# A four-layer graph network on one core: the order of the first loads and of the set-up ahead of the adjacency loop

## Chip, cores and metric

One core of one Trainium2 chip runs the program. The metric is the device time of one execution in microseconds. Three timed runs of the kernel before gave 1767.42, 1767.92 and 1768.36 us; the profile was taken from one further execution of 1763.75 us, whose first to last instruction span 1761.4 us.

## What is computed

3125 nodes with 128 features each, 100000 edges sorted by dst, one of four types an edge. Four layers, each on the normalised and rectified x, and each added to x:

```
edge_index = jnp.stack([src, dst])
deg = jnp.maximum(jax.ops.segment_sum(jnp.ones(dst.shape, jnp.float32), dst, num_segments=3125), 1.0)
h = jnp.maximum(_layernorm(x, axis=-1), 0.0)
x = x + _L0_gnn_ref(h, edge_index, ...)          # two mean convolutions, 128 -> 256 -> 128
h = jnp.maximum(_layernorm(x, axis=-1), 0.0)
x = x + _L1_gnn_ref(h, src, dst, edge_type_4, ...)  # three gated steps, messages by edge type
h = jnp.maximum(_layernorm(x, axis=-1), 0.0)
x = x + _L2_gnn_ref(h, edge_index, ...)          # two convolutions with self loops, scaled by degree
h = jnp.maximum(_layernorm(x, axis=-1), 0.0)
x = x + _L3_gnn_ref(h, L3_gnn_W, L3_gnn_b, deg, deg, src, dst)
```

## The kernel before

Engines are programmed apart, in one block each (SyncE, GpSimd, TensorE, ScalarE, VectorE), and meet by semaphores only; each engine runs its instructions in the order in which its block issues them. That order, and the order of DMA issues on each engine's queue, is all there is to set the order of the work.

The sums over edges are done by matmuls with an adjacency matrix of edge counts. The kernel makes it first: the nodes are cut into 98 groups of 32, and for each group TensorE multiplies one-hot tiles of the edges' sources and destinations, ScalarE copies the counts to a stage, and SyncE writes the stage to DRAM (`columns`, L521, L903, L260). VectorE makes the one-hot tiles for it from `keys` (L1188 to L1198), one group after the other, and this loop of 98 groups starts with the first L1188. The first layer's first sum is done inside the loop, with `op`, which holds the normalised and rectified x as a high and a low half-width part. After the loop the remaining sums read the adjacency back by pieces (L622).

This change lies ahead of the loop. What happens there:

- *Edges.* SyncE loads dst, src and the types as [125 rows, 800] (L243, L245). VectorE packs an edge into 32 bits (L1028 to L1031), and SyncE writes the packed edges and a pad to DRAM (L249, L250; semaphore `packed_out`).
- *Heads.* The first dst of each of the 125 rows (`hcol`) is spread over TensorE as a diagonal (L1018, L434) and compared with the starts of the 1568 two-node windows (L1021, L1023): this gives, for each window, the row of dst in which it starts (`rowidx`).
- *Rows and windows.* The windows come in WG = 14 sets of 112. For set w, GpSimd gathers the 112 rows by index (`row_of`, L367), VectorE counts in each how many entries lie ahead of the window (L1130, L1132, `startidx`), and GpSimd gathers 128 packed edges from there (L378). The rows have four buffers, so set w + 4 is gathered after window w.
- *Layernorm of x.* VectorE makes the statistics of three blocks after each count (`first_norm`, L1038), then variances (L1044 to L1049), ScalarE the roots (L838), and VectorE normalises into `hn` (L1061) in two halves.
- *Weights.* ScalarE issues all weight and bias loads and those of x (L789 to L817), which fill the first 34 us of its instructions. TensorE transposes the weights (L444, L451), ScalarE copies them (L822, L825). VectorE spreads a bias (`weights_ready(5)`, L1096 to L1100), TensorE makes bias rows and four weight products (L456 to L467), ScalarE copies them (L828, L831, `mw`), VectorE and TensorE make norms of them (`weights_ready(8)`, L1105 to L1110, L471), ScalarE their root (L867).
- *Codes and keys.* In two halves (8 and 6 sets) VectorE splits the packed edges into six code tiles (L1145 to L1163), TensorE transposes them by four sets (L479, 24 quads in two banks), and ScalarE copies each quad to `keys` or `kw` (L874).
- *First operand.* VectorE counts valid edges (L1166), makes the high part of `op` (L1168, L1169) and the low part (L1070), waits for the last key, clears three small tiles (L1177) and enters the loop.

## Time and profile before

| | |
|---|---|
| median of three timed runs | 1767.92 us |
| profiled execution, its own time | 1763.75 us |
| its span, first to last instruction | 1761.4 us |
| TensorE busy | 1595.4 us (91%) |
| VectorE busy | 602.9 us (34%) |
| ScalarE busy | 361.8 us (21%) |
| first instruction of the adjacency loop | at 99.82 us |
| loop, with its tail | 99.82 to 376 us |

The shares are averages over the whole span, and stages differ: in the loop VectorE is busy for most of the time, after it TensorE is. Ahead of the loop each engine waits in turn. The views used below are the timeline (instructions in order of time, with the idle time of the engine ahead of each and what ended it), the busy time in given stretches, and the DMA queues in given stretches: q1 is SyncE's queue (edges, packed write), q10 is ScalarE's (x, weights), q0 is GpSimd's (gathers of rows and windows). Shares there are of all 16 DMA engines.

### The profile page before, as it was taken

Reading aid. Unit: us, or ns where it says so; the run is one execution under the profiler, and the core shown is the slowest. Engines: PE = TensorE matmul, PEld = TensorE weight load, DVE = VectorE, ACT = ScalarE, POOL = GpSimd, SP = SyncE. Lnnn points to the kernel's source line nnn. Section 1 sums busy time; section 2 is a strip of 40 time slices with the busy share of each in tenths; the row PEclk is TensorE's granted clock in tenths of the full one; section 3 lists DMA queues with packets and bytes.
Section 4 is the critical chain, followed back from the end, with each engine's and each line's share of the span. In section 5 each row is a group of like instructions: output and inputs, shape, how many; then the busy total and the mean of one; then the engine's idle time right before and its main releaser. Section 6 shows DMA issues by size and latency. Waiting matters only on the chain.

```text
span 1761.4 us, 25296 instructions
## 1 busy us (share of the span) xinstructions
PE 1595.4 (91%) x9228; PEld 958.5 (54%) x9228; DVE 602.9 (34%) x1258; ACT 361.8 (21%) x532; POOL 28.1 (2%) x39
## 2 busy tenths in 40 slices
PE   1369999989969999999999999999999998899797
PEld 0258888885635555555555555455555556455444
DVE  3899999854482000001000000200000005224422
ACT  0366666641031111111000000200000001110000
POOL 2300000000000000000000000000000000000000
PEclk9679999989989999999999999999999999899899
DMA  6235555552423333332433333233333320233322
GB/s 161 80 91 146 148 150 150 140 161 99 168 71 127 127 127 130 130 131 99 164 130 130 130 130 129 99 131 126 126 125 124 125 91 1 81 148 113 116 102 98
DMA packets 131985, 213.86 MB, mean 121 GB/s; under 512 B 59140, under 2 KB 115195, under 8 KB 117583
## 3 DMA queue, kind: packets, MB, share of 16 engines
q1 hardware_dynamic: 124848, 203.93, 34.0%
q0 software_dynamic: 1568, 5.82, 1.1%
q10 hardware_dynamic: 5502, 3.19, 0.8%
q8 instruction: 46, 0.75, 0.2%
q14 instruction: 21, 0.16, 0.0%
HBM read 170.77 MB, written 42.14 MB: 121 GB/s over the span
## 4 chain that ended last, share of the span: by engine, by line
PE 78%; DVE 11%; issue 7%; ACTq 2%; DVEq 1%; ACT 1%; DMA 0%
PE ps L622 59%; PE ps L730 4%; PE ps L521 3%; DVE hr L1061 1%; DVE ring L1188 1%; PE ps L493 1%; ACTq L796 1%; DVE ring L1198 1%; PE ps L740 1%; PE ps L739 1%; PE ps L736 1%; PE ps L734 1%; PE ps L735 1%; PE ps L738 1%; DVE bst L1038 1%
## 5 line engine op out<-in xcount | busy, mean ns | idle before, releaser
L622 PE MATMUL ps<-ring,op 128*128 128x448 fp8e4 x5488 | 1047.5, 354 | 16.3 <-DVE op L1070 12.7
L622 PEld LDWEIGHTS ps<-ring,op 128*128 128x128 f16 x5488 | 537.8, 98 | 526.7 <-issue 19.4
L1443 DVE TENSOR_TENSOR tmp<-ps,T 128x448 f32<-128x448 f32 x21 | 13.1, 625 | 752.0 <-PE ps L730 752.0
L521 PE MATMUL ps<-ring 128*128 128x104 f16 x1568 | 164.3, 273 | 27.1 <-DVE ring L1198 23.6
L521 PEld LDWEIGHTS ps<-ring 128*128 128x128 f16 x1568 | 142.5, 114 | 45.1 <-DVE ring L1198 36.8
L967 ACT ACTIVATE tmp<-ps 128x448 f32<-128x448 f32 x84 | 45.5, 541 | 547.3 <-PE ps L622 547.2
L1190 DVE TENSOR_TENSOR ring<-iota,tmp 128x2048 f16<-128x2048 f16 x98 | 119.5, 1219 | 8.8 <-PE ps L521 8.8
L1198 DVE TENSOR_TENSOR ring<-ring,T 128x1664 f16<-128x1664 f16 x98 | 100.5, 1025 | 13.7 <-DVE ring L1193 1.9
L903 ACT ACTIVATE ring<-ps 128x832 uint16<-128x832 f32 x98 | 79.6, 864 | 37.9 <-PE ps L521 37.5
L903 ACT ACTIVATE hr<-ps 128x832 uint16<-128x832 f32 x98 | 79.7, 865 | 36.7 <-PE ps L521 36.3
L971 ACT ACTIVATE tmp<-ps,brz 128x448 f32<-128x448 f32 x21 | 13.3, 634 | 271.6 <-PE ps L738 271.6
L730 PE MATMUL ps<-tmp,WT 128*128 128x448 f32 x168 | 66.6, 539 | 0.0
L730 PEld LDWEIGHTS ps<-tmp,WT 128*128 128x128 f32 x168 | 31.9, 190 | 25.3 <-issue 23.4
L493 PE MATMUL ps<-ring,op 128*128 128x224 fp8e4 x350 | 41.4, 258 | 0.0
L493 PE MATMUL ps<-hr,op 128*128 128x224 fp8e4 x350 | 40.5, 259 | 0.2 <-ACT hr L903 0.2
L1188 DVE TENSOR_TENSOR ring<-iota,tmp 128x416 f16<-128x416 f16 x98 | 36.1, 369 | 0.3 <-DVE hr L1177 0.3
L838 ACT ACTIVATE st<-st,epsc 128x12 f32<-128x12 f32 (+1 forms) x8 | 2.4, 305 | 160.6 <-DVE st L1049 160.6
L1445 DVE SCALAR_TENSOR_TENSOR tmp<-ps,bcol,tmp 128x448 f32<-128x448 f32 x21 | 14.4, 684 | 61.4 <-ACT tmp L971 61.4
L421 PE MATMUL ps<-ident,hr 128*128 128x128 f32 x50 | 12.5, 425 | 24.8 <-DVE hr L1061 15.7
L493 PEld LDWEIGHTS ps<-hr,op 128*128 128x128 f16 x350 | 31.5, 99 | 0.5 <-ACT hr L903 0.5
L493 PEld LDWEIGHTS ps<-ring,op 128*128 128x128 f16 x350 | 31.3, 100 | 0.0
L1061 DVE TENSOR_SCALAR hr<-x_nm,st 128x128 f32<-128x128 f32 x100 | 26.4, 341 | 0.3
(240 smaller groups left out, 1014.0 us busy)
## 6 DMA issues: line engine op xcount, KB each, us to landing
ring<-adjacency SPq DMA_DIRECT2D x112, 1400.0 KB, 6.0
adjacency<-ring SPq DMA_DIRECT2D x49, 384.0 KB, 2.7
adjacency<-hr SPq DMA_DIRECT2D x49, 384.0 KB, 2.7
adjacency<-ring SPq DMA_DIRECT2D x98, 8.0 KB, 2.3
adjacency<-hr SPq DMA_DIRECT2D x98, 8.0 KB, 2.3
out<-x_nm SPq DMA_DIRECT2D x1, 1536.0 KB
T<-in_dst SPq DMA_DIRECT2D x1, 390.6 KB
T<-in_src SPq DMA_DIRECT2D x1, 390.6 KB
```

The source lines that it names most:

```text
L493: t = mm(ps[:, bank, 0:HC2].rearrange("p (g d) -> p g d", d=GD), op[:, b, r, :], staged[side][:, UNTYPED, b], start=(b == 0 and r == 0), s ...
L521: t = mm(ps[:, q * 2 + w % QW // 4, at:at + OC].rearrange("p (k c two) -> p k c two", k=KM, two=2), ohp[:, s, w, :], oho[:, s, w, :, :, :] ...
L622: t = mm(ps[:, bank, 0:CH].rearrange("p (g d) -> p g d", d=GD), op[:, b, r, :], ring8[:, slot, b], start=(b == 0 and r == 0), stop=(b == HB))
L730: t = mm(ps[:, 2, 0:CH], WT[:, ET + k, :], tmp[:, k, :], start=(k == 0), stop=(k == KT - 1))
L734: mm(ps[:, 3, 0:CH], WT[:, HH + 0, :], hc, start=True, stop=False)
L735: mm(ps[:, 4, 0:CH], WT[:, HH + 1, :], hc, start=True, stop=False)
L903: A(stage16[s][:, :, QW * q:QW * (q + 1)], src, ACT.Copy).then_inc(S("stage_ready"), 1)
L967: A(tmp[:, k, :], ps[:, k % 2, 0:CH], ACT.Copy).then_inc(S("ty_sum"), 1)
L1061: t = v.tensor_scalar(hn[:, b, :], x_nm[:, b, :], st[:, 0, b:b + 1], st[:, 3, b:b + 1], ALU.subtract, ALU.mult)
L1188: v.tensor_tensor(ohh[:, s], pairs(HC), key(KH, HC), ALU.is_equal).then_inc(S("oh_h"), 1)
L1190: v.tensor_tensor(ohp[:, s].rearrange("p w (c two) -> p w c two", two=2), pairs(P), key(KP, P), ALU.is_equal)
L1198: v.tensor_tensor(oho[:, s], wide_h, wide_k, ALU.mult).then_inc(S("oh_ready"), 1)
```

## The change

1. ScalarE waits for the packed write before it issues any load; then it issues the seven loads of the weights that are transposed, then x and the last block of x, then the rest.
2. The heads are compared on the 125 rows with the starts of all 1568 windows, in half width (`starts16`, from a new iota on GpSimd), and 14 products with a column of ones count them.
3. The rows have seven buffers (RB), three of them in the half of `hr` that is free by then.
4. VectorE does the first nine counts alone, and the statistics by five blocks at the last five counts; the spread of the bias moves to the last count, the weights' norms behind all codes. Normalising moves between the two halves of the codes.
5. ScalarE makes the high part of the first operand from `hn`, between the key copies of the two halves; the weights' root comes last, and TensorE waits for it ahead of the loop.
6. VectorE calls the general path (taken when a flag is 0; it is 1 here) once more, ahead of the first product.

The core of the diff, with "..." where lines are left out:

```diff
+RB = 7
...
+        starts = T[0:ER, 2 * NP:2 * NP + NW].bitcast(I32)
+        starts16, below = (T[0:ER, NP:2 * NP].bitcast(F16)[:, i * NW:(i + 1) * NW] for i in range(2))
...
+        rows_i += [row[0:WP, i * EC:(i + 1) * EC].bitcast(I32) for i in range(RB - 4)]
...
+            g.iota(starts, [[WD, NW]], base=0, channel_multiplier=0).then_inc(S("starts"), 1)
...
-            for w in range(4):
+            for w in range(RB):
                 row_of(w)
...
-                if w + 4 < WG:
-                    row_of(w + 4)
+                if w + RB < WG:
+                    row_of(w + RB)
...
-            pe.wait_ge(S("heads"), 1)
-            pe.wait_ge(S("ones"), 1)
-            mm(ps[:, 0, 0:ER], ones[0:ER, :], hdiag[:, :], start=True, stop=True).then_inc(S("heads_mm"), 1)
+            pe.wait_ge(S("below"), 1)
+            for g in range(WG):
+                t = mm(ps[0:WP, 0, g:g + 1], below[:, g * WP:(g + 1) * WP], ones16[0:ER, 0:1], start=True, stop=True)
+            t.then_inc(S("below_mm"), 1)
...
+            pe.wait_ge(S("norms"), 1)
+            mm(ps[:, 1, 0:4], ones[:, :], bound[:, 0:4], start=True, stop=True).then_inc(S("norms_mm"), 1)
             pe.wait_ge(S("keys"), len(KEY_QUADS))
+            pe.wait_ge(S("bounds"), 1)
...
-            act.dma_start(x_nm[:, 0:NB - 1, :], a["x"][0:(NB - 1) * P, :].rearrange("(b p) d -> p b d", p=P)).then_inc(S("x_in"), 16)
+            act.wait_ge(S("packed_out"), 32)
...
             act.dma_start(raww[:, 13, :], a["L3_gnn_W"]).then_inc(S("raw_in"), 16)
+            act.dma_start(x_nm[:, 0:NB - 1, :], a["x"][0:(NB - 1) * P, :].rearrange("(b p) d -> p b d", p=P)).then_inc(S("x_in"), 16)
+            act.wait_ge(S("x_pad"), 1)
+            act.dma_start(x_nm[0:NLAST, NB - 1, :], a["x"][(NB - 1) * P:N, :]).then_inc(S("x_in"), 16)
...
-                for h, (lo, hi) in enumerate(HALVES if name != "l0" else ()):
+                for h, (lo, hi) in enumerate(HALVES):
                     act.wait_ge(S("ln_ln"), n + h)
                     t = A(op[:, lo:min(hi, HB), 0, :], hn[:, lo:min(hi, HB), :], ACT.Relu)
...
-            layernorm("l0", after_roots=weight_norms)
-            for q, (half, kq, g0) in enumerate(KEY_QUADS):
...
+            layernorm("l0", after_roots=lambda: copy_keys(0))
+            copy_keys(1)
+            weight_norms()
...
-            v.tensor_scalar(hdiag[:, :], ident[0:ER, 0:ER], hcol[:, :], None, ALU.mult).then_inc(S("heads"), 1)
-            dve.wait_ge(S("heads_mm"), 1)
...
+            v.tensor_scalar(below, starts16, hcol[:, :], None, ALU.is_gt).then_inc(S("below"), 1)
+            dve.wait_ge(S("below_mm"), 1)
+            link(v.tensor_scalar(small[0:WP, 1, :], ps[0:WP, 0, 0:WG], -1.0, 0.0, ALU.add, ALU.max))
...
-                if w == 5:
+                if w == 13:
                     dve.wait_ge(S("wt_copied"), 4)
...
-                if w == 8:
+                if w == 14:
                     dve.wait_ge(S("mw"), 1)
...
-                if w == 0:
+                if w == 9:
                     dve.wait_ge(S("x_in"), 32)
-                if w < 9:
-                    statistics(3 * w, min(3 * w + 3, NB))
-                if w == 9:
+                if w >= 9:
+                    statistics(5 * w - 45, 5 * w - 40)
+                if w == 13:
                     for lo, hi in HALVES:
                         variance(lo, hi)
...
+                if h == 0:
+                    for n, (lo, hi) in enumerate(HALVES):
+                        dve.wait_ge(S("ln_std"), n + 1)
+                        link(v.reciprocal(st[:, 3, lo:hi], st[:, 2, lo:hi]))
+                        normalise(lo, hi).then_inc(S("ln_ln"), 1)
+
+            weights_ready(14)
...
-            v.tensor_scalar(op[:, 0:HB, 0, :], hn[:, 0:HB, :], 0.0, None, ALU.max).then_inc(S("ln_high"), 1)
-            v.tensor_scalar(op[0:HP, HB, 0, :], hn[0:HP, HB, :], 0.0, None, ALU.max).then_inc(S("ln_high"), 1)
-            dve.wait_ge(S("ln_high"), 2)
-            for lo, hi in HALVES:
+            for h, (lo, hi) in enumerate(HALVES):
+                dve.wait_ge(S("ln_high"), h + 1)
                 relu_low(lo, hi).then_inc(S("ln_op"), 1)
...
+            general("l0a")
             product(0, lambda b0, n, p3: scaled_sum(b0, n, hn, rdeg_nm, p3, hT))
```

How instructions stand on an engine is shown at two places; the words in brackets are the semaphores waited for, and the changed kernel's lines are numbered a few higher.

ScalarE's first issues, before (`hr` holds the weights that are transposed, `wl` and `wr` are two that are not):

```order
L789 DMA x_nm<-in_x 128x24x128
L796 DMA hr<-in_L_gnn_W_et 128x128
L796 DMA hr<-in_L_gnn_W_et 128x3x128
L796 DMA hr<-in_L_gnn_W_ih 128x3x128
L796 DMA hr<-in_L_gnn_W_hh 128x3x128
L796 DMA hr<-in_L_gnn_i_w 128x256
L797 DMA hr<-in_L_gnn_j_w 128x128
L798 DMA hr<-in_L_gnn_W 128x128
L799 DMA wl<-in_L_gnn_W_l 128x256
L800 DMA wr<-in_L_gnn_W_r 128x256
```


and now:

```order
L801 DMA hr<-in_L_gnn_W_et 128x128 [waits packed_out]
L801 DMA hr<-in_L_gnn_W_et 128x3x128
L801 DMA hr<-in_L_gnn_W_ih 128x3x128
L801 DMA hr<-in_L_gnn_W_hh 128x3x128
L801 DMA hr<-in_L_gnn_i_w 128x256
L802 DMA hr<-in_L_gnn_j_w 128x128
L803 DMA hr<-in_L_gnn_W 128x128
L804 DMA x_nm<-in_x 128x24x128
L806 DMA x_nm<-in_x 53x128 [waits x_pad]
L807 DMA wl<-in_L_gnn_W_l 128x256
L808 DMA wr<-in_L_gnn_W_r 128x256
```


The first weight load carries the wait for the packed write, and everything behind it on this engine starts after it. x and its last block stand between the two kinds of weights; the last block stood behind the biases.

VectorE at its first counts (L1130, of gathered rows) and statistics (L1038, of x), before:

```order
L1033 CAST iota<-iota_i 128x128 [waits consts]
L1130 TENSOR_SCALAR T,small<-ring,wbase 112x800 [waits row_in0]
L1132 SCALAR_TENSOR_TENSOR small_i<-small 112x1 [waits dve_chain]
L1038 BN_STATS bst<-x_nm 128x6 [waits x_in]
L1038 BN_STATS bst<-x_nm 128x6 x2
L1130 TENSOR_SCALAR T,small<-ring,wbase 112x800 [waits row_in1,dve_chain]
L1132 SCALAR_TENSOR_TENSOR small_i<-small 112x1 [waits dve_chain]
L1038 BN_STATS bst<-x_nm 128x6 x3
L1130 TENSOR_SCALAR T,small<-ring,wbase 112x800 [waits row_in2,dve_chain]
L1132 SCALAR_TENSOR_TENSOR small_i<-small 112x1 [waits dve_chain]
```


and now, at the ninth to eleventh count (L1136; statistics are L1049):

```order
L1136 TENSOR_SCALAR T,small<-ring,wbase 112x800 [waits row_in1]
L1138 SCALAR_TENSOR_TENSOR small_i<-small 112x1 [waits dve_chain]
L1136 TENSOR_SCALAR T,small<-ring,wbase 112x800 [waits row_in2]
L1138 SCALAR_TENSOR_TENSOR small_i<-small 112x1 [waits dve_chain]
L1049 BN_STATS bst<-x_nm 128x6 [waits x_in]
L1049 BN_STATS bst<-x_nm 128x6 x4
L1136 TENSOR_SCALAR T,small<-ring,wbase 112x800 [waits row_in3,dve_chain]
L1138 SCALAR_TENSOR_TENSOR small_i<-small 112x1 [waits dve_chain]
L1049 BN_STATS bst<-x_nm 128x6 x5
```


The wait for x stood behind the first count and stands behind the tenth. The ten counts ahead of it wait for their rows alone.

## Rows read from the trace of the kernel before

**Rows 1.** Windows: us; busy PE, PEld, DVE, ACT, POOL; clock; DMA share; GB/s.

```profile
73.35:99.82 26.47, 10.97 (x84) 6.63 (x84) 24.86 (x47) 18.71 (x24) 1.19 (x2) 0.50 0.02 5
99.82:376.00 276.18, 253.62 (x2471) 226.22 (x2472) 251.00 (x491) 181.67 (x249) 0.00 (x0) 0.99 0.53 145
```

**Rows 2.** Timeline, edges and packing: start, length, engine, line, what [idle <-releaser].

```profile
7.58 0.15 DVE L1017 CAST hcol<-T 125x1 f32<-125x1 int32 x1 [5.20 <-DMA T<-in_dst]
15.04 0.94 POOL L367 DMA_INDIRECT ring<-in_dst,small_i  x1 [0.31 <-issue]
23.09 0.58 DVE L1028 TENSOR_SCALAR T<-T 125x800 int32<-125x800 int32 x1 [9.74 <-DMA T<-in_edge_type]
...
26.36 0.26 SPq L249 DMA_DIRECT2D packed_edges<-T  x1
...
34.59 0.94 POOL L378 DMA_INDIRECT ring<-packed_edges,small_i  x1 [16.14 <-DMA packed_edges<-pad_i]
```

**Rows 3.** DMA queues, 4 to 4.25 us, edges' queue: packets, MB, share.

```profile
q1 hardware_dynamic: 10, 0.03, 31.5%
```

**Rows 4.** DMA queues, 4 to 12 us, ScalarE's queue (x).

```profile
q10 hardware_dynamic: 627, 1.26, 68.7%
```

**Rows 5.** DMA queues, 20 to 21 us: GpSimd's gathers and ScalarE's queue.

```profile
q0 software_dynamic: 56, 0.26, 97.0%
...
q10 hardware_dynamic: 10, 0.00, 2.2%
```

**Rows 6.** DMA queues, 44 to 48 us, GpSimd's gathers.

```profile
q0 software_dynamic: 160, 0.66, 59.4%
```

**Rows 7.** Timeline, ScalarE's issues and the first use of x.

```profile
1.73 10.79 ACTq L796 DMA_DIRECT2D hr<-in_L_gnn_W_et  x2
...
22.75 0.45 ACTq L799 DMA_DIRECT2D wl<-in_L_gnn_W_l  x1
...
33.88 0.26 ACTq L817 DMA_DIRECT2D x_nm<-in_x  x1
...
37.06 0.68 DVE L1038 BATCH_NORM_STATS2 bst<-x_nm 128x6 f32<-128x128 f32 x3 [9.43 <-DMA x_nm<-in_x]
...
37.27 0.87 ACT L822 ACTIVATE WT<-ps 128x512 f32<-128x512 f32 x2 [0.72 <-PE ps L444]
```

**Rows 8.** Timeline, weights' products, counts, variances and normalising.

```profile
47.14 0.56 DVE L1096 TENSOR_TENSOR WT<-WT 128x384 f32<-128x384 f32 x1
...
48.24 2.04 PE L456 MATMUL ps<-brow,ones 1*128 1x512 f32 x2 [9.15 <-DVE tmp L1100]
...
56.14 0.60 ACT L831 ACTIVATE mw<-ps 128x512 f32<-128x512 f32 x1 [1.86 <-PE ps L467]
...
56.76 1.28 ACT L838 ACT_TABLE_LOAD   x1
...
58.81 1.05 DVE L1130 TENSOR_SCALAR_CACHE_REDUCE T<-ring,wbase 112x800 f32<-112x800 int32 x1
...
61.76 1.04 DVE L1130 TENSOR_SCALAR_CACHE_REDUCE T<-ring,wbase 112x800 f32<-112x800 int32 x1
...
63.18 3.17 DVE L1061 TENSOR_SCALAR hr<-x_nm,st 128x128 f32<-128x128 f32 x12
```

**Rows 9.** Timeline, key copies, second half's codes, first operand's parts.

```profile
79.43 7.22 ACT L874 ACTIVATE T<-ps 128x896 f16<-128x896 f32 x8 [0.35 <-PE ps L479]
...
83.18 0.56 DVE L1145 COPY ring<-ring 112x768 int16<-112x768 int16 x1
...
93.29 1.76 DVE L1168 TENSOR_SCALAR op<-hr 128x3072 f16<-128x3072 f32 x1
...
95.22 3.92 DVE L1070 SCALAR_TENSOR_TENSOR op<-hr,op 128x1536 f16<-128x1536 f32 x4
```

**Rows 10.** Groups by form on ScalarE: count | busy us, mean ns | idle.

```profile
L843 ACT ACTIVATE op<-hr 128x1536 f16<-128x1536 f32 x6 | 8.9, 1483 | 16.1 <-DVE hr L1061 16.1
```

**Rows 11.** Timeline, VectorE between degrees and the first product.

```profile
396.47 0.16 DVE L1289 TENSOR_TENSOR brz<-bcol 128x2 f32<-128x2 f32 x1 [0.56 <-DVE st L1280]
```

More of the change, by code:

```diff
@@ L365, in row_of @@
             def row_of(w):
[L367 removed]
+                pool.indirect_dma_start(out=rows_i[w % RB], out_offset=None, in_=a["dst"].rearrange("(r c) -> r c", c=EC),
                                         in_offset=bass.IndirectOffsetOnAxis(ap=small_i[0:WP, 0, w:w + 1], axis=0)
[L369 removed]
+                                        ).then_inc(S(f"row_in{w % RB}"), 16)
             pool.wait_ge(S("rowidx"), 1)
[L372 removed]
+            for w in range(RB):
                 row_of(w)
@@ L468, in _ @@
             t.then_inc(S("mw_mm"), 1)
-            pe.wait_ge(S("norms"), 1)
-            mm(ps[:, 1, 0:4], ones[:, :], bound[:, 0:4], start=True, stop=True).then_inc(S("norms_mm"), 1)
             for q, (half, kq, g0) in enumerate(KEY_QUADS):
@@ L831, in _, with copy_keys @@
             A(mw[:, :, :].rearrange("p a b -> p (a b)"), ps[:, 2, 0:4 * D], ACT.Copy).then_inc(S("mw"), 1)
+            def copy_keys(half):
+                for q, (h, kq, g0) in enumerate(KEY_QUADS):
+                    if h != half:
+                        continue
+                    n = min(4, WG - g0)
+                    act.wait_ge(S("keys_t"), q + 1)
+                    to = keys[:, kq, g0 * WP:(g0 + n) * WP, :] if kq < KU else kw[:, g0 * WP:(g0 + n) * WP, kq - KU, :]
+                    A(to, ps[:, 5 + q % 2, 0:n * WP].unsqueeze(2).broadcast_to([P, n * WP, 2]), ACT.Copy).then_inc(S("keys"), 1)
             def layernorm(name, after_roots=None):
```

28 lines of the change are left out of this document (5 added, 23 removed).

## Prediction

> **What bounds the kernel now.** I read the busy time by stretch first. From 99.82 us on, the loop that builds the adjacency keeps VectorE busy for 251.0 of 276.2 us, 91% [rows 1]. The change touches nothing in it and, but for one conditional, nothing behind it. So the loop and all that follows move as one block, and the question is when the loop begins. In the 26.5 us ahead of it VectorE is busy for 24.9 and the DMA engines for 2% of the time: by then it is a chain of VectorE work [rows 1].
>
> The timeline before that shows where the chain is late. dst reaches its first reader at 7.58 us, the other two edge arrays only at 23.09; packing ends at 26.36, and GpSimd's first window gather starts at 34.59, when the packed write has landed [rows 2]. The DMA windows say why the edges are slow: the edge queue moves 10 packets in 0.25 us and holds 31.5% of the engines, which is five of sixteen [rows 3]. While x is loaded beside it, x takes 68.7% [rows 4]. Later the row gathers hold up to 97% and leave the queue of ScalarE 2.2% [rows 5]. So the transfers compete, and the change orders them anew.
>
> **The change part by part.** I follow the chain to the loop's first instruction. "X" is the time at which x, its last block too, reaches VectorE; it was 37.06 [rows 7].
>
> *Edges alone.* The three loads are 375 rows of 3200 B. At 40 packets a us [rows 3] they need 9.4 us instead of the 20 they took; from a start at 2 to 3 us and 1 us to the reader that is about 13.3, 10 us earlier than 23.09 (dst, a third of it, was read at 7.58, so data start by 3.5). It cannot be less, since five engines were already full. Packing keeps its 3.27 us (23.09 to 26.36), so the write is issued at 16.6. It took 8.2 us [rows 2]. Alone it would need 3.1 us at the edges' rate and about 3.2 us from issue to reader, as the last block of x did [rows 7], 6.3 in all; but seven row gathers (2.5 MB, where there were four) now run at the same time, and may hold it for 3 us more than before, 11. I take 9: it lands at 25.7, between 23 and 28, where it was 34.59.
>
> *Heads by products.* From hcol at 7.58 to the second row gather at 15.04, so 6.1 to the first at a pace of 1.25 [rows 2]: of this a compare and a sum over 1750 columns go; a compare of 1568 half-wide values and 14 one-column products come. Between nothing and 4 us is saved; I take 3, so the gathers start near 10. On the end it is worth nothing: the cover is the packed write, which every window gather still awaits. Without that cover it would be worth its 3 us.
>
> *Seven buffers.* GpSimd issues a gather every 1.25 us when nothing stops it (0.94 and a gap of 0.31 [rows 2]). After 25.7 it alternates 7 windows and 7 rows, until 43, and the last row lands near 46. VectorE's counts are no longer late for it.
>
> *Weights, then x, after the packed write.* This is the price. By their shapes 0.92 MB of weights and 1.57 MB of x used to start at 0.8 us; now their data start at about 27.9 (2.2 us after the issue, an estimate within the 3.2 that x's last block took to its reader [rows 7]). x moved 1.26 MB in 8 us at 68.7% [rows 4], 0.229 MB a us of whole engines; 2.49 MB want 10.9 us of them. Beside it the gathers, at just this pace, held 59.4% [rows 6]. What they leave until 46 us is 41% of 18.1 us, 7.4; the other 3.5, at some 90%, take 3.9. x is in at 49.9. ScalarE could issue nothing behind x until x was nearly through (10.79 us for two issues [rows 7]), so the last block of x, which needs 3.2 us, comes 2.2 us after: **X = 52.1**. Ends: if nothing shared the engines, 27.9 + 10.9 + 2.2 = 41; if the gathers left nothing, as at 20 us [rows 5], 46 + 10.9 + 2.2 = 59. I take 52 because the row nearest in pace is that of [rows 6].
>
> The gathers' packets are 4.6 KB (0.26 MB in 56) and those of x 2.0 KB [rows 4, 5]. The Trainium skill (DMA: Bandwidth & Descriptors, section "Queues, rings and completion order") says that an engine takes turns between its queues packet by packet, which would give x 30% and not 41%. By that rule X is 54 and the time 1770.6; the packet counts of [rows 5], 56 to 10, are not equal turns, so I stay with the measured shares.
>
> *From X to the loop.* Two chains run side by side, and the second starts late because ScalarE has 21 issues left behind x.
> - VectorE waits for x at the tenth row. Then 5 statistics (3 took 0.68 [rows 7]) and four times a count (1.2) with 5 more, and the variances (a count and they took 2.95 [rows 8]): 12.2 us. ScalarE begins the last block's issue at X - 3.2, its other 21 issues took 11.1 us (22.75 to 33.88), and the weights' copies were through 4.0 after that (38.14) [rows 7]: X + 12.2 as well. So no wait is added by them, but none is to spare. Bias columns, 1.0 [rows 8]: X + 13.2.
> - The first half's codes, 9.8 (73.35 to 83.18 [rows 1, 9]): X + 23.0. The roots must be there by then. TensorE needs 7.9 us from the bias columns to ScalarE's copy of the products, which takes 0.6; a table load of 1.28 and two roots of 0.3 follow [rows 8]: X + 23.6. VectorE waits 0.6 us.
> - Normalising, 12 blocks in 3.17, so 7.0 with the reciprocals [rows 8]; the second half's codes and the valid count, 10.1 (83.18 to 93.29); the weights' norms, 2.0 (56.74 to 58.81 [rows 8]); the low parts, 3.9. VectorE could go on at X + 46.6.
> - ScalarE: 12 key copies at 0.9 [rows 9], the two high parts at 1.48 with 0.29 for the rest [rows 10], then the other 12 copies. All 24 were 18.7 us busy [rows 1], so those are 7.9, and 1.7 of small waits: 23.6 + 10.8 + 3.3 + 9.6 = X + 47.3.
>
> VectorE waits for the last key 0.7 us, clears three tiles (0.6), and the loop begins at **X + 48** = 100.1, where it was 99.82: 0.3 later. The queue order matters: ScalarE's high parts stand ahead of the second half's keys, so they delay the chain by their 3.3 us.
>
> VectorE's own high part took 1.76 and 0.2 [rows 9], less than ScalarE's 3.3. The Trainium skill (ScalarE: Activation LUTs, section "Rules for kernel authors") advises VectorE for relu. By that rule, with the work left on VectorE, its chain would be X + 48.6 and the loop 1.3 us later, 1769.8; here the rows speak for the move, since VectorE has the fuller queue.
>
> *Small ones.* VectorE also gets one conditional for the general path, not taken, just ahead of the first product: between nothing and 0.56, the longest gap at such a place [rows 11]; I take 0.3. The norms' product and its root move behind the keys and end before VectorE's low parts do; TensorE's new wait for the root is covered by the 2.7 us in which VectorE makes the first operands. The casts of the new compare lie ahead of dst's arrival.
>
> **Sum.** 0.3 + 0.3 = 0.6 us on the profiled execution: 1763.75 becomes 1764.4. The runs' median is 4.2 above that execution, so the forecast is **1768.5**. A measurement of this kernel can tell 0.2%, 3.5 us, from no change.
>
> **The rivals.**
> - *x comes early* (faster). If ScalarE's queue takes its share ahead of the gathers, as it did beside the edges with 68.7% [rows 4], X is near 45, the loop begins at 93 and the time is 1761.4; at the floor of 41 it is 1757.4. It decides from X under 48. For it: the gathers' rows are not needed for the end and could well be the ones that wait. Against it: [rows 5], and 2.49 MB in 15 us would want three quarters of all engines.
> - *The gathers starve x* (slower). With the share of [rows 5], X is 57 and the loop at 105: 1773.4, at the end of 59 1775.4. It decides from X over 55. For it: row gathers in flight together took nearly everything at 20 us. Against: at the alternating pace they held 59%.
> - *The write is not early* (it does not do what it says). If seven gathers keep the packed write until 31, ScalarE starts 5 us later and the time is 1773.8. For it: the write uses the same five engines as the edges; against: most of the gathers' data are through by 22.
>
> **How the numbers follow.** The forecast's case, X from 48 to 55, has 0.47; early x 0.27; starved x 0.19; the late write 0.07. The first is within 0.2%, so same 0.47, faster 0.27, slower 0.26. The range leaves out about 0.1 on each side: from 1760, inside the early case, to 1775, near the end of the starved one. The likeliest case alone is 1764.4 to 1771.4.
>
> **What would show it.** The first window gather at 24 to 28; the first statistics at 52 after a wait of over 10 us for x; no further wait of VectorE over 1 us up to the first loop operand at 100; the loop as long as before, 276 us. A first statistics instruction before 48 or after 55 makes the forecast wrong, and so would a chain from there that is not 46 to 50 us long.

## The result, and the profile after

The changed kernel took 1757.74 us, the median of five runs (1755.74 to 1763.76), beside 1768.36 for the kernel before on the same chip: a ratio of 0.9945, 95% interval 0.9925 to 0.9965. It is faster by 10.6 us, where no change was forecast, and 2.3 us under the range. Two later batches of the same kernel, run among the experiments, gave ratios of 0.9952 (0.9938 to 0.9966) and 0.9956 (0.9940 to 0.9971); over all 18 runs its median is 1760.8 us, just inside the range, and they lie between 1754.55 and 1766.21. That spread is part of the story.

The first profile is of the fastest of the first five runs: 1755.74 us, with a span of 1753.9. Its timeline, with start, length, engine, line, operation and in brackets the idle time ahead and what ended it:

```profile
6.24 0.15 DVE L1032 CAST hcol<-T 125x1 f32<-125x1 int32 x1 [1.86 <-DMA T<-in_dst]
9.28 1.08 POOL L370 DMA_INDIRECT ring<-in_dst,small_i  x1 [4.76 <-DVE small_i L1036]
12.96 0.58 DVE L1039 TENSOR_SCALAR T<-T 125x800 int32<-125x800 int32 x1 [3.97 <-DMA T<-in_edge_type]
16.23 0.26 SPq L251 DMA_DIRECT2D packed_edges<-T  x1
24.02 0.92 ACTq L801 DMA_DIRECT2D hr<-in_L_gnn_W_et  x2
24.77 0.93 POOL L381 DMA_INDIRECT ring<-packed_edges,small_i  x1 [6.31 <-DMA packed_edges<-pad_i]
28.64 3.94 ACTq L806 DMA_DIRECT2D x_nm<-in_x  x1
31.52 1.05 DVE L1136 TENSOR_SCALAR_CACHE_REDUCE T<-ring,wbase 112x800 f32<-112x800 int32 x1 [4.70 <-DMA ring<-in_dst,small_i]
37.74 1.05 DVE L1136 TENSOR_SCALAR_CACHE_REDUCE T<-ring,wbase 112x800 f32<-112x800 int32 x1 [4.97 <-DMA ring<-in_dst,small_i]
44.75 1.06 DVE L1049 BATCH_NORM_STATS2 bst<-x_nm 128x6 f32<-128x128 f32 x5 [3.23 <-DMA x_nm<-in_x]
57.54 0.69 DVE L1151 COPY ring<-ring 112x1024 int16<-112x1024 int16 x1
78.00 2.87 ACT L859 ACTIVATE op<-hr 128x1536 f16<-128x1536 f32 x2
91.58 0.37 DVE L1198 TENSOR_TENSOR ring<-iota,tmp 128x416 f16<-128x416 f16 x1 [0.29 <-DVE hr L1187]
```

Against [rows 2], the edges are in 10.1 us earlier (12.96 for 23.09) and the first window gather starts 9.8 us earlier. x is first used 7.7 us later than in [rows 7], at 44.75, and the loop still starts 8.2 us earlier, at 91.58 where it was 99.82. From the first window gather to the codes, VectorE's three longest waits are for something that comes by DMA: 4.70 and 4.97 us for rows, 3.23 for x.

The same stretches as in [rows 1], by busy time:

```profile
24.00:44.75 20.75, 1.94 (x8) 1.57 (x8) 5.97 (x16) 0.16 (x1) 15.10 (x17) 1.00 0.95 252
44.75:57.54 12.79, 2.63 (x10) 1.86 (x10) 12.23 (x52) 3.84 (x6) 4.48 (x5) 1.00 0.48 104
57.54:91.58 34.04, 18.69 (x114) 12.57 (x114) 31.54 (x77) 24.54 (x34) 0.00 (x0) 0.66 0.00 1
91.58:367.80 276.22, 253.92 (x2482) 227.43 (x2483) 251.58 (x494) 182.18 (x250) 0.00 (x0) 0.99 0.53 145
```

From 24 us to x the DMA engines are 95% full and VectorE is busy for 6.0 of 20.8 us; from x to the loop it is the other way round, with VectorE busy for 43.8 of 46.8 us. So the transfers set X, and VectorE's work behind X sets the loop.

The DMA queues show what x met. From 32 to 34 us:

```profile
q10 hardware_dynamic: 281, 0.58, 104.6%
q0 software_dynamic: 2, 0.01, 2.2%
```

and from 36 to 40 us:

```profile
q0 software_dynamic: 180, 0.65, 62.0%
q10 hardware_dynamic: 215, 0.39, 45.3%
```

For two microseconds ScalarE's queue had everything, the mirror image of [rows 5]; then the gathers took 62%, near the 59.4% of [rows 6], and ScalarE's queue fell to about 0.1 MB a us.

### The profile page after: what moved, and what is told of

The parts are those of the page before. It is cut to its first block, busy times and chain, and to the rows that moved or that the text cites. A ratio compares the mean times of both kernels' runs of the same rounds, so it can differ in the third digit from the quotient of the medians.

```text
span 1753.9 us, 25318 instructions
## 1 busy us (share of the span) xinstructions
PE 1595.1 (91%) x9240; PEld 957.9 (55%) x9240; DVE 598.5 (34%) x1255; ACT 364.3 (21%) x535; POOL 30.5 (2%) x40
## 3 DMA queue, kind: packets, MB, share of 16 engines
q1 hardware_dynamic: 124848, 203.93, 34.1%
q0 software_dynamic: 1568, 5.82, 1.2%
## 4 chain that ended last, share of the span: by engine, by line
PE 78%; DVE 10%; issue 7%; DMA 2%; DVEq 1%; ACT 1%; ACTq 0%; SPq 0%
PE ps L627 60%; PE ps L735 4%; PE ps L526 3%; DVE hr L1072 2%; DVE ring L1198 1%; DVE ring L1208 1%; PE ps L498 1%; DVE bst L1049 1%; DMA x_nm<-in_x 1%; PE ps L745 1%; PE ps L741 1%; PE ps L743 1%; PE ps L739 1%; PE ps L744 1%; PE ps L740 1%
## 5 line engine op out<-in xcount | busy, mean ns | idle before, releaser
L984 ACT ACTIVATE tmp<-ps,brz 128x448 f32<-128x448 f32 x21 | 13.3, 635 | 271.5 <-PE ps L743 271.5
L448 PE MATMUL ps<-ident,hr 128*128 128x128 f32 x14 | 3.5, 427 | 42.1 <-DMA hr<-in_L_gnn_W 23.7
L498 PE MATMUL ps<-ring,op 128*128 128x224 fp8e4 x350 | 41.4, 258 | 0.0
L424 PE MATMUL ps<-ident,hr 128*128 128x128 f32 x50 | 12.7, 427 | 24.8 <-DVE hr L1072 15.7
```

The source lines that it names most:

```text
L498: t = mm(ps[:, bank, 0:HC2].rearrange("p (g d) -> p g d", d=GD), op[:, b, r, :], staged[side][:, UNTYPED, b], start=(b == 0 and r == 0), s ...
```

## The same kernels profiled again

One profile each turned out to be too little, so two later runs of the changed kernel and one of the kernel before carry a profile of their own.

> The changed kernel itself once more, on the chip of the other three: the start of the loop in its profile says how far that of one profile (91.6 us) can be trusted. If transfers that compete fall differently from run to run, x is first used 1 to 4 us from 44.8 and the loop starts as far from 91.6; if not, both come within 0.5 us. The time is 1756 to 1760 us either way.

> The changed kernel a third time, on the chip of the kernel before: its first profile had x at 44.8 and the loop at 91.6 us (1755.7 us), its second x at 50.9 and the loop at 97.7 us (1761.3 us). If the packed write, which shares the engines with the row gathers, lands now early and now late, and moves all behind it, x less the first window's gather is 20 to 23 us in this profile too, and the distance from x to the loop 46 to 47.5 us; the time is 1756 to 1762 us. If something else moves x, the first window is at 24 to 25 us with x past 48, or the other way round.

The changed kernel again, 1761.28 us:

```profile
28.36 0.93 POOL L381 DMA_INDIRECT ring<-packed_edges,small_i  x1 [9.82 <-DVE small_i L1138]
50.88 1.06 DVE L1049 BATCH_NORM_STATS2 bst<-x_nm 128x6 f32<-128x128 f32 x5 [5.71 <-DMA x_nm<-in_x]
63.66 0.69 DVE L1151 COPY ring<-ring 112x1024 int16<-112x1024 int16 x1
97.73 0.37 DVE L1198 TENSOR_TENSOR ring<-iota,tmp 128x416 f16<-128x416 f16 x1 [0.28 <-DVE hr L1187]
```

A third time, 1762.05 us:

```profile
25.91 0.94 POOL L381 DMA_INDIRECT ring<-packed_edges,small_i  x1 [7.35 <-DMA packed_edges<-pad_i]
50.87 1.06 DVE L1049 BATCH_NORM_STATS2 bst<-x_nm 128x6 f32<-128x128 f32 x5 [7.96 <-DMA x_nm<-in_x]
97.81 0.37 DVE L1198 TENSOR_TENSOR ring<-iota,tmp 128x416 f16<-128x416 f16 x1 [0.28 <-DVE hr L1187]
```

x is at 50.9 in both, 6.1 us later than in the first profile, and the loop 6.2 later; the distance from X to the loop is 46.8, 46.9 and 46.9. So X is not one number for this program, while the way from X to the loop is fixed. Whether X goes with the run or with the chip isn't told apart: the second and third profiles were taken on two chips, and on a further one e9 below, whose code is the same up to X, has 45.7. That the eight runs on the third profile's chip spread from 1754.55 to 1766.21 speaks for the run. The packed write alone doesn't explain it: from the first window gather to X it is 20.0, 22.5 and 25.0 us, the last past the 20 to 23 that I had expected, and the third run's window gather was only 1.1 us later than the first's.

> The kernel before once more, with a profile of its own: the one shown ahead of the prediction was of a run of 1763.75 us, the lowest of its kind, where the median is 1768.4. If a run's time is decided ahead of the loop, where the transfers compete, the loop of a run of 1768 us starts 3 to 5 us after 99.8, and span less start stays at 1661 to 1662 us; if it is decided behind it (the clock), the loop starts within 1 us of 99.8 and the rest is 1664 to 1667 us.

The kernel before again, 1768.99 us:

```profile
36.66 0.94 POOL L378 DMA_INDIRECT ring<-packed_edges,small_i  x1 [17.86 <-DMA packed_edges<-pad_i]
38.54 0.68 DVE L1038 BATCH_NORM_STATS2 bst<-x_nm 128x6 f32<-128x128 f32 x3 [9.17 <-DMA x_nm<-in_x]
101.47 0.38 DVE L1188 TENSOR_TENSOR ring<-iota,tmp 128x416 f16<-128x416 f16 x1 [0.28 <-DVE hr L1177]
```

Its loop starts 1.65 us later than in the profile of 1763.75 us, and span less start is 1665.7 where it was 1661.6: neither of my two cases, but some of each. TensorE, which is at work for most of the time behind the loop, is busy for 1600.4 us in it and for 1595.4 in the profile of 1763.75 us, with the same matmuls: behind the loop's last pass the clock granted to it is at the lower of its two levels, 1.2 of 2.4 GHz, for 92.1 us, where that was 81.3. In the three profiles of the changed kernel this is 81.5, 84.2 and 81.5 us, and TensorE's busy time 1595.1 to 1595.5. So the profile on which the prediction rests was of a quick run at both places; the first of the changed kernel was quick ahead of the loop only, with 1662.3 us behind its start beside 1661.8 and 1662.5.

## The experiments

Each kernel ran five rounds, beside the kernel before on the same chip (medians 1768.0 to 1769.3 us). "X" is the start of the first statistics; a loop start is read from one profile and may be off by the six microseconds just shown where x is waited for. In e1, e2, e3, e7, e11, e14 and e15 VectorE did not wait for x there, so x was in by X or earlier. The kernels ran on several chips (e1 to e4 on one; e5, e6, e7 and e9 on a second; e8, e10 and e11 on a third; e12 to e15 and the changed kernel's second batch on a fourth), so across these the ratios compare better than the medians. "Changed" gives all 18 runs and the three profiles.

| kernel | runs | median us (lowest to highest) | ratio to before | X | loop |
|---|---|---|---|---|---|
| changed | 18 | 1760.8 (1754.6 to 1766.2) | 0.9945, 0.9952, 0.9956 | 44.8, 50.9, 50.9 | 91.6, 97.7, 97.8 |
| e1 no hold | 5 | 1758.3 (1756.6 to 1761.1) | 0.9945 (0.9931 to 0.9959) | 46.0 | 93.4 |
| e2 hold for edges | 5 | 1755.5 (1754.3 to 1756.8) | 0.9923 (0.9909 to 0.9936) | 43.7 | 91.2 |
| e3 x first | 5 | 1755.1 (1753.7 to 1756.8) | 0.9920 (0.9907 to 0.9934) | 41.4 | 91.6 |
| e4 before, with hold | 5 | 1776.4 (1773.1 to 1778.3) | 1.0047 (1.0033 to 1.0061) | 45.2 | 108.5 |
| e5 wide edges | 5 | 1755.3 (1751.9 to 1755.6) | 0.9923 (0.9910 to 0.9936) | 43.5 | 91.0 |
| e6 old counts | 5 | 1760.7 (1759.1 to 1762.8) | 0.9961 (0.9949 to 0.9974) | 39.5 | 98.0 |
| e7 four rows | 5 | 1758.7 (1756.0 to 1761.9) | 0.9952 (0.9939 to 0.9965) | 46.9 | 94.7 |
| e8 old heads | 12 | 1765.4 (1760.5 to 1769.2) | 0.9981 (0.9971 to 0.9991) | 50.8 | 98.3 |
| e9 high part on VectorE | 6 | 1760.1 (1756.4 to 1763.5) | 0.9954 (0.9942 to 0.9966) | 45.7 | 95.1 |
| e10 short rows | 4 | 1750.3 (1748.9 to 1751.6) | 0.9897 (0.9883 to 0.9912) | 41.1 | 86.1 |
| e11 wide, short | 4 | 1747.5 (1747.3 to 1748.3) | 0.9885 (0.9871 to 0.9900) | 34.1 | 82.5 |
| e12 late rows | 7 | 1764.8 (1762.1 to 1766.5) | 0.9970 (0.9959 to 0.9982) | 53.1 | 100.6 |
| e14 x, then windows | 5 | 1760.7 (1758.2 to 1764.8) | 0.9959 (0.9945 to 0.9973) | 48.8 | 97.3 |
| e15 statistics early | 4 | 1745.3 (1744.0 to 1748.5) | 0.9867 (0.9852 to 0.9882) | 27.7 | 78.6 |

**The wait for the packed write.** Taken out of the changed kernel (e1), set on the edge loads instead (e2), with x ahead of the weights behind it (e3), and put alone into the kernel before (e4):

```diff
-            act.wait_ge(S("packed_out"), 32)      # e1
+            act.wait_ge(S("edges_in"), 32)        # e2, in its place
```

> The change without ScalarE's wait for the packed write; all else as changed. Theory (the hold lets the edges through, and that is what the gain hangs on): edges come near 23 us again, the first window gather near 34, VectorE is then held by rows and not by x; the codes start near 61 us where they start at 57.5, the loop near 95 where it starts at 91.6, about 1761 us. Rival (holding the loads back is a cost that the rest of the change pays for): x and weights are in early, the loop starts before 88, under 1755 us. If the hold does nothing, 1757.7 as the change.

> The change with ScalarE held only until the three edge loads are in (about 13 us) and not until the packed write has landed (24 us). Theory (edges must be alone, the write need not): x is in near 38, the write lands at 25 to 28, the loop starts near 86, about 1752 us. Rival (the packed write suffers from the loads as the edges do): the first window gather comes after 30, the loop starts at 91 or later, 1757 us or more.

> The change with x and its last block issued ahead of the weights, both still after the packed write. Theory (the time of x sets the loop's start, at a distance of 47 us): x in near 39.5 for 44.75, but the weights' copies on ScalarE end at 54 to 55 as before, so 2 us at most: about 1756 us, loop near 89.5. Rival (the last weight copy sets it, not x): no change, 1757.7.

> The kernel before with one line more: ScalarE waits for the packed write before any load. Theory (the hold pays only with the rest of the change, since VectorE asks for x after its first count and the last block of x is ScalarE's last load): first window gather near 25, first statistics near 60, the loop near 122, about 1790 us. Rival (early windows are the whole gain): 1760 us or less.

Alone the wait makes the kernel before slower by 0.47%: x comes 8.1 us later than in [rows 7], and the order of VectorE's work there has all counts behind it. In the changed kernel it gains nothing: without it the edges are read at 18.47 us and the first window is gathered at 33.17, close to the 34 expected, and yet the median is 2.5 us lower, inside the spread. e2 and e3 are the ones that tell. Both have x in before the first profile had it, VectorE never waits for x in them (it waits for rows), and all ten of their runs are at or below 1756.83 us, where 4 of the 18 of the changed kernel are. The gain stays small because something else then holds the loop: e2's starts 5 us after the 86 of its theory, with rows waited for until 42.48, and in e3 VectorE waits 1.82 us for the weights' copies behind x. Both ran on one chip, where the changed kernel itself did not, so that they make the quick case the rule is likely and not shown; e1, on that chip, has 1756.6 to 1761.1.

**Order of the counts, row buffers, high part.** Each undone alone:

```diff
-                if w >= 9:
-                    statistics(5 * w - 45, 5 * w - 40)
+                if w < 9:                          # e6
+                    statistics(3 * w, min(3 * w + 3, NB))
...
-RB = 7
+RB = 4                                             # e7
...
-                for h, (lo, hi) in enumerate(HALVES):
+                for h, (lo, hi) in enumerate(HALVES if name != "l0" else ()):   # e9, and VectorE makes it
```

> The change with VectorE's order of counts and statistics as before: x waited for after the first count, three blocks after each of nine counts, variances at the tenth. Theory (the gain is that ten counts are done while x is under way): x in near 45 as in the change, all counts behind it, codes at 68 for 57.5, the loop near 102, about 1768 us. Rival (the early edges are the gain, the order of counts is not): loop at 93 or earlier, under 1760 us.

> The change with four row buffers in place of seven. Theory (rows behind the packed write hold the last counts): the last row is issued near 50 for 41 us and lands near 53, the last count is 2 us later, loop near 94, about 1760 us. Rival (x holds the counts, rows do not): no change, 1757.7 us; or faster, since fewer gathers delay the packed write.

> The change with the first operand's high part on VectorE again, after the valid count, and not on ScalarE between the key copies. By the rows VectorE's chain is then 2.0 us longer and ScalarE's 3.3 shorter: loop 1.3 us later, about 1759 us. Rival (ScalarE's key copies are the bound of that stretch, and the high part delays them): loop 1 to 2 us earlier, about 1756 us.

Read against the first profile, e6 had lost 6.5 us of loop start, and I first took the order of the counts for the gain. Against the other two it loses nothing: with the old order X is 39.5 and the codes start at 63.4, where the changed kernel has X at 50.9 and codes at 63.7. VectorE's nine early counts would pay only where x comes early, and the median, 1760.7, is that of the changed kernel. But e9, on e6's chip and with the new order, starts its codes at 58.5, so where x is early the order may be worth up to 5 us of loop start; this isn't settled. Four buffers cost nothing that can be told either (1758.7). The high part on VectorE makes X to loop 49.4 us where the three profiles of the changed kernel have 46.8 to 46.9. From the first half's codes to the loop it is 36.6 us, where the three have 34.0 to 34.1 and the other kernels with the same code there (e1, e2, e3, e5, e6, e7, e8, e12, e14) 34.5 to 34.7: so ScalarE's part is worth 1.9 to 2.6 us of loop start, though the medians don't resolve it.

One part undone at a time shows nothing where two parts stand in for each other. Without the hold (e1), seven buffers let the rows run ahead of a window gather at 33.17; with four buffers (e7), the window gather at 22.56 makes room early. The last row is issued at 49.25 and 48.47 us in them, and at 61.57 in the kernel before, which has neither. Both undone together was not tried.

**The heads.** e8 counts them as the kernel before did.

```diff
-            v.tensor_scalar(below, starts16, hcol[:, :], None, ALU.is_gt).then_inc(S("below"), 1)
+            v.tensor_scalar(hdiag[:, :], ident[0:ER, 0:ER], hcol[:, :], None, ALU.mult).then_inc(S("heads"), 1)
...
+            link(v.tensor_reduce(small[0:WP, 0, :], below3, AX.X, ALU.add))
```

> The changed kernel with the heads counted as in the kernel before: a diagonal of heads, one product with ones, a comparison over all 14 windows and a sum on VectorE. Heads at no cost to the end (the prediction's claim): VectorE spends some 3 to 4 us more before the first window's rows, the packed write at 16 us has 8 us to land all the same, so the first window's gather stays within 24 to 26 us, the loop starts within 1 us of 91.6, and the time is that of the changed kernel, 1756 to 1759 us. Heads on the path: the first window's rows come 2 to 4 us later, and so do x and the loop, 1759 to 1762 us.

This is the miss that mattered: 1765.4 us over 12 runs, 4.6 above the changed kernel, though its window gathers start as early (24.61). Its profile, of a run of 1767.84 us, doesn't show it:

```profile
50.82 1.06 DVE L1049 BATCH_NORM_STATS2 bst<-x_nm 128x6 f32<-128x128 f32 x5 [9.99 <-DMA x_nm<-in_x]
98.30 0.38 DVE L1198 TENSOR_TENSOR ring<-iota,tmp 128x416 f16<-128x416 f16 x1 [0.29 <-DVE hr L1187]
```

X is that of the later two profiles of the changed kernel and the loop 0.5 us behind theirs. Span less start is 1667.1, 4.6 to 5.3 more than in the three, and that goes with the granted clock and not with the heads: 91.7 us at the lower level behind the last pass, TensorE busy for 1600.1 us, where e9, with the products, has 91.8 and 1600.5. The clock isn't the whole loss of e8, though. With a mean granted clock of 0.966 or more its nine runs have a median of 1764.5 us and the changed kernel's thirteen 1760.8, most of them on other chips. Two explanations were left, so e12 keeps the products and only holds the first row gather until the edges are in:

```diff
             pool.wait_ge(S("rowidx"), 1)
+            pool.wait_ge(S("edges_in"), 32)
```

> The changed kernel, heads by products and all, but GpSimd holds its first row gather until the edges are in, some 3.7 us later (13.0 for 9.3 us). Gathers that run before ScalarE's queue opens are what the products buy: less of the rows is in by 24 us, the rest stands beside weights and x, x is first used at 48 to 52 instead of 44.8 us, the loop starts at 96 to 99, and the time is 1761 to 1766 us, as with the old heads. The old heads cost through something else (VectorE's own four microseconds, another region of memory): x at 44 to 46, the loop at 91 to 93, and 1755 to 1759 us.

```profile
13.50 1.24 POOL L370 DMA_INDIRECT ring<-in_dst,small_i  x1 [8.97 <-DMA T<-in_edge_type]
25.36 1.05 DVE L1137 TENSOR_SCALAR_CACHE_REDUCE T<-ring,wbase 112x800 f32<-112x800 int32 x1 [6.46 <-DMA ring<-in_dst,small_i]
53.11 1.07 DVE L1050 BATCH_NORM_STATS2 bst<-x_nm 128x6 f32<-128x128 f32 x5 [11.85 <-DMA x_nm<-in_x]
```

1764.8 us, as with the old heads, and here a loss stands ahead of the loop: X is 2.2 us after the later of the changed kernel's two values, the loop 2.8. So a later start of the gathers alone costs 4 us beside the changed kernel on the same chip (1760.85), though the two ratios' intervals overlap (from 0.9959 and up to 0.9966). The gathers from 8 to 24 us, by the DMA queues, in the changed kernel's first profile, e8, e12 and e7:

```profile
q0 software_dynamic: 546, 2.46, 53.4%
q0 software_dynamic: 414, 1.91, 40.5%
q0 software_dynamic: 344, 1.60, 33.9%
q0 software_dynamic: 320, 1.43, 33.7%
```

Seven rows are 2.51 MB, four 1.43. So when ScalarE's queue opens, next to nothing of what was issued is left in the changed kernel, 0.6 MB in e8 and 0.9 in e12; in e7 nothing is, and e7 loses nothing although it has moved the least. What counts would then be what is issued and not yet moved at 24 us. That this is also what the old heads cost is argued, from the nearly equal medians; e8's profile, with an X like the changed kernel's, doesn't show it.

**What x meets.** In e14 GpSimd holds the first window, and with it rows 8 to 14, until x is in.

```diff
                     pool.wait_ge(S("packed_out"), 32)
+                    pool.wait_ge(S("x_in"), 32)
```

> The changed kernel, but GpSimd holds the first window's gather, and with it rows 8 to 14, until x is in: ScalarE's queue has the engines to itself from about 24 us. The gathers are what slows x: at the 0.28 to 0.30 MB/us that the queue took without the edges, x is in at 32 to 36 us, nine or more us before 44.8. ScalarE's queue is slow by itself (small packets, its own issue): x is in at 40 or later. What it costs behind: the last seven rows are gathered one every 2.5 us from there on, so the last count is at 51 to 55, codes start at 57 to 61, the loop at 91 to 95, and the time is 1757 to 1762 us.

Its timeline, and ScalarE's queue from 32 to 36 us:

```profile
37.53 0.93 POOL L382 DMA_INDIRECT ring<-packed_edges,small_i  x1 [18.98 <-DMA x_nm<-in_x]
48.78 1.05 DVE L1050 BATCH_NORM_STATS2 bst<-x_nm 128x6 f32<-128x128 f32 x5
```

```profile
q10 hardware_dynamic: 1015, 1.18, 106.9%
```

Without gathers beside it x is in at 37.5, somewhat after the 32 to 36 expected and 7 to 13 us earlier than in the changed kernel, and the queue moves 0.295 MB a us; beside them, between 36 and 44 us in the first profile, it moved 0.71 MB in 8 us, 0.09. So what is left of x when the gathers get going is paid at a third of the rate. The time is unchanged because the rows come later instead: X is 48.8, behind the counts, though x has been in for 11 us.

**Fewer bytes.** e5 cuts edges and packed write as 80 rows of 1250 instead of 125 of 800; e10 gathers rows of 200 edges instead of 800, 3.8 MB less; e11 does both, with ScalarE's wait on the edge loads; e15 adds to that the statistics four counts earlier.

```diff
+PR, PC = 80, 1250                                  # e5, e11, e15
...
+SR, SC = 4, 200                                    # e10, e11, e15
...
-                if w >= 9:
-                    statistics(5 * w - 45, 5 * w - 40)
+                if 5 <= w <= 9:                    # e15
+                    statistics(5 * w - 25, 5 * w - 20)
```

> The change with the three edge arrays and the packed write cut into 80 rows of 1250 in place of 125 of 800 (the 125 row heads come by a small load of their own). Theory (the edges ran on five DMA engines, and the 24 us ahead of the weights' loads are spent on that): 80 rows run on all 16, edges in near 7 us, packing 1.7 us longer since 80 lanes do it, first window gather near 19 for 24.8, x near 39 for 44.8, loop near 86, about 1752 us. Rival (the row gathers fill the engines anyway, and the later stages are bound by them): first window earlier, but the loop within 2 us of 91.6, 1756 to 1758 us.

> The changed kernel with rows of 200 edges gathered instead of 800: four heads per partition are compared, 56 small products, and 14 gathers of 90 KB instead of 358 KB, so 3.8 MB less goes to the core ahead of the loop, and a count takes a quarter of its time. Bytes ahead of x and VectorE's work behind them set the loop's start: at the 252 GB/s that the stretch up to x shows, 3.8 MB is 15 us; with counts some 0.7 us shorter each, x is used by 34 to 40 us, codes start near 48, the loop starts at 80 to 85, and the time is 1746 to 1752 us. Bytes are not what x waits for (the latency of each gather, one behind the other, or the queue of ScalarE by itself): first statistics stay at 43 to 46, the loop starts at 86 to 92 from the shorter counts alone, and the time is 1753 to 1758 us.

> The short rows, and with them the edges and the packed write cut as 80 rows of 1250 (the heads come by a small load of their own), and ScalarE held until the edges are in rather than until they are written. Bytes ahead of x set the loop's start: the edges are in at 8 to 9 us, weights and x start there, x is in at 26 to 33 us, the loop starts at 76 to 83 us, and the time is 1742 to 1749 us. Once the bytes are few, VectorE's own chain (counts, statistics, codes) or the gathers' latency sets it: the loop starts no more than 2 us before that of the short rows alone, and so the time.

> The short rows with the wide edges, and the statistics four counts earlier (with the counts of windows 6 to 10 instead of 10 to 14), since in that kernel VectorE waits for rows for about ten us between 20 and 44 while x is in at 27. VectorE's work behind the last row sets the loop's start: 3 to 4 us of it move into those waits, codes start at 43.5 to 45 instead of 47.9, the loop starts at 78 to 80, and the time is 1743 to 1745 us. The window gathers set it, which GpSimd issues one each 1.24 us until 51: codes start no earlier than 47, the loop at 82, 1747 us.

With the wide cut the edges are read at 8.15 us instead of 12.96 and the first window starts at 18.26, yet x comes hardly earlier than in the first profile, 43.5, and the loop starts at 91.0, about as the rival had it: the same bytes are ahead of it. With short rows the bytes go, and the times follow: 1750.3, and 1747.5 with both, as expected of the theory that bytes ahead of x count. A count takes 0.42 us there and not 1.05, so e10 doesn't show the bytes alone: four counts stand behind X, and X to loop is 45.0 us where it was 46.8. X in e10 was 41, not 34 to 40: ScalarE's queue opens at 23.5 there, hardly before the changed kernel's 24.0, and the loop starts 1 us after the time expected. In e11 x is not waited for, and e15 finds it in at 27.7, but the counts wait for GpSimd, which issues a gather each 1.24 us, so that X is at 34.1. e15 puts the statistics into these waits:

```profile
27.68 1.05 DVE L1055 BATCH_NORM_STATS2 bst<-x_nm 128x6 f32<-128x128 f32 x5
45.02 0.69 DVE L1157 COPY ring<-ring 112x1024 int16<-112x1024 int16 x1 [0.69 <-DMA ring<-packed_edges,small_i]
78.62 0.37 DVE L1204 TENSOR_TENSOR ring<-iota,tmp 128x416 f16<-128x416 f16 x1 [0.29 <-DVE hr L1193]
```

1745.3 us, 1.33% under the kernel before (0.9852 to 0.9882) and the best of all.

## Why the prediction was wrong

Step by step, with the forecast first and then the three profiles of the changed kernel:

| step | forecast | first | second | third |
|---|---|---|---|---|
| first row gather | 10 | 9.28 | 9.36 | 9.66 |
| first window gather | 25.7 (24 to 28) | 24.77 | 28.36 | 25.91 |
| X | 52.1 | 44.75 | 50.88 | 50.87 |
| X to loop | 48 | 46.8 | 46.9 | 46.9 |
| loop start | 100.1 | 91.58 | 97.73 | 97.81 |

- **What bounds it**: right in the main: in the loop's window VectorE is busy for 251.58 of 276.22 us, as in [rows 1], and the loop's start decides. What varies behind it comes under the sum.
- **Edges alone**: right, 13.3 forecast for their reader, 12.96 measured.
- **From X to the loop**: right within 1.2 us, though in part by luck: ScalarE's issues behind x took 18 us (32.61 to 50.61 in the first profile) and not 11.1, but they began 12 us ahead of X and not 3. The trade of the high part was right too and larger than forecast: 1.9 to 2.6 us for 1.3. The Trainium skill (ScalarE: Activation LUTs, section "Rules for kernel authors") advises VectorE for relu, as the faster for each element. The rows agree with that, 1.76 us on VectorE [rows 9] for 2.87 on ScalarE; e9 disagrees for this place, where VectorE has the fuller queue.
- **X, the failing step**: "What they leave until 46 us is 41% of 18.1 us" gave ScalarE's queue one steady share. The first profile has it at 105% for 2 us and near 40% later. Two other terms of the step helped: the queue's data began at 25.1 us and not at 27.9, and alone it moves 0.28 MB a us of whole engines (0.295 at 106.9% in e14) and not 0.229. So X was 44.75, the rival that I had named and given 0.27. In the two other profiles the step holds, at 50.9. The error was to treat X as one value that the shares fix, when one program has it at 45 in one profile and at 51 in another.
- The rule of equal turns, packet by packet (the Trainium skill, DMA: Bandwidth & Descriptors, section "Queues, rings and completion order"), is not far from the row of 36 to 40 us, 180 packets to 215, though 55 of the 180 carry 4 bytes. In that rule a packet is a run of descriptors, and that the packets counted here are the same unit is not shown. From 32 to 34 us it is 2 to 281, while GpSimd had issued three gathers (at 28.48, 29.71 and 30.95 us) of which the row's first data packet went at 33 us. Why they lay still is open; neither that rule nor my steady share foresaw it, and with the rule X would have been later still, 54.
- **The heads "worth nothing"**: wrong, by 4.6 us in the medians (e8). I priced the earlier gathers by what waits for them, the packed write, and not by the engines that they leave free for x later, which e12 shows to cost 4 us. That it is the same loss in e8 is argued.
- **Seven buffers**: with four the time is no worse (e7). That counts are "no longer late" for the gathers was wrong: VectorE waited 4.70 and 4.97 us for rows in the first profile, which cost nothing since x came later still.
- **The sum, the other failing step**: even with X at 50.9 the time is 1761 to 1762, not 1768.5. Of the 12.8 us by which the first profile's run lies under the forecast 8.5 stand ahead of the loop, of the 7.2 and 6.5 of the others 2.4 and 2.3; the remaining 4.2 to 4.9 are in all three. The forecast moved the profiled run of 1763.75 us by 0.6 and added the 4.2 that lay between it and the median, as if they came with every kernel. A run of the median (1768.99, its second profile) starts its loop 1.65 later and takes 4.1 more behind it. Taken against that profile, the changed kernel of 1762.05 us starts its loop 3.7 earlier (101.47 to 97.81) and takes 3.2 less from there to the end of its span (1665.7 to 1662.5). Of the 3.2 the loop has 1.0: from first to last pass it is 270.5 and 270.4 us in the two profiles of before and 269.5 in all three after. Most of the rest is TensorE's clock: it is busy for 1600.4 us in the one and 1595.5 in the other, as between the two profiles of before. Why it was granted less in the one isn't known. Why the loop is 1.0 shorter stays open too: six of its 97 intervals are shorter, and all kernels e1 to e3 and e5 to e15 have 269.5 or 269.6 us where e4 has 270.5, so it is none of the parts that were taken back.
- **The conditional**: 0.65 us ahead of the first product (389.15 in the first profile), a little over the 0 to 0.56.

What is shown, then: of the parts that were taken back, one at a time, only the heads cost time that the medians tell, and a later start of the row gathers alone costs about as much; the high part on ScalarE is worth 1.9 to 2.6 us of loop start by the distance from the codes. The wait for the packed write gains nothing here and costs 8 us alone. Normalising between the codes and the move of the weights' norms were not taken back, so the gain, some 8 us between the medians, is not fully accounted for. Why x is complete at 45 us in some profiles and at 51 in others stays open. The traces narrow it: of the 768 packets of 2 KB in which x comes, without its last block, 95% had ended at 39.5, 43.0 and 41.4 us in the three, and the last at 41.9, 49.3 and 46.9. So a few late packets make up half of the difference or more. By the DMA queues 2.85, 3.04 and 3.11 MB had gone through ScalarE's queue by X, where weights and x are 2.5: packets of later loads had gone ahead of x's last ones. An engine that lags would explain both, and it wasn't tried.

## What to carry to other kernels

When many transfers compete, count the bytes that must pass before the one that the chain waits for, and move what can go into the idle stretch ahead of it: a step with slack for its own reader can still pay by clearing the engines. Profile a kernel more than once before a few microseconds are read from it, on both sides, and compare profiles whose times are near the medians. A wait that orders transfers is worth trying in several places, since here the same wait cost 8 us alone and nothing in the changed kernel, and at two other places (e2, e3) went with quick runs throughout. And a part that is free to take back may be covered by another: take both back before calling it useless.

## What the runs showed of the hardware

- One program, three profiles on two kinds of X, 6.1 us apart, with all instructions the same; and behind the loop's start the span varies without a change of code there, from 1659.1 us (e14) to 1667.1 (e8), the one with a mean granted clock of 0.968 and TensorE busy for 1594.9 us, the other with 0.963 and 1600.1.
- A load of 125 rows holds five of sixteen engines [rows 3]; cut into 80 rows, the same bytes had 74.9% of them from 4 to 8 us (e5):

```profile
q1 hardware_dynamic: 176, 0.71, 74.9%
```

- Two queues that both have transfers issued and unfinished don't keep one ratio: ScalarE's queue had 2.2% of the engines in [rows 5] and 104.6% in the first profile after, each time for a microsecond or two.
- ScalarE's issue of x's last block took 3.94 us in the first profile, 4.59 and 5.03 in the others: the engine that issues is held while x's packets go, as the 10.79 us of [rows 7] had shown. But not until x is "nearly through": when the issue ended, 30, 43 and 50% of x's 768 packets had, and 84% at the end of the 10.79 us.
